# Turning x and y of most groups by DMA transposes instead of TensorE, in a pre-norm attention and FFN block

**Trace summary.** How to read it: one execution, slowest core, us unless ns; L and a number is a source line. 1 busy time by engine, 2 the same in 40 slices (tenths; PEclk the granted TensorE clock), 3 DMA queues, 4 the chain that set the end, 5 groups by cost and what they waited for, 6 DMA issues and landing times.

```text
span 473.7 us, 12042 instructions; the slowest of 8 cores (469.2 to 473.7 us)
## 1 busy us (share of the span) xinstructions
PE 412.8 (87%) x4410; PEld 286.0 (60%) x4410; DVE 415.6 (88%) x898; ACT 322.6 (68%) x950; POOL 312.3 (66%) x298
## 2 busy tenths in 40 slices
PE   0375989688979999999999999999999999789676
PEld 0263667357746885678657864786578655655332
DVE  4898869998999999999999999999999879989651
ACT  1454659978875698469847985689658964886311
POOL 3984014646885788567856795669656965865881
PEclk9996779879989999999999999999999999989998
DMA  6986302330115011501251024202320232000301
GB/s 182 269 159 187 84 2 52 77 94 4 41 46 139 3 41 46 151 35 25 50 140 59 14 56 114 89 2 68 91 68 2 68 78 80 1 3 1 91 22 66
DMA packets 22666, 33.20 MB, mean 70 GB/s; under 512 B 6656, under 2 KB 7680, under 8 KB 22608
## 3 DMA queue, kind: packets, MB, share of 16 engines
q1 hardware_dynamic: 20640, 32.26, 25.5%
q0 software_dynamic: 416, 0.17, 0.3%
q10 hardware_dynamic: 1552, 0.01, 0.2%
HBM read 15.64 MB, written 4.19 MB: 42 GB/s over the span
## 4 chain that ended last, share of the span: by engine, by line
PE 41%; DVE 23%; POOL 16%; issue 11%; ACT 6%; DMA 2%; SPq 1%; DVEq 0%; POOLq 0%; ACTq 0%
PE wide L507 26%; POOL msum L1115 3%; DVE prob L1413 3%; PE ps_loc L553 3%; POOL prob L1174 3%; DVE negm L1416 3%; PE ps_pt L538 3%; DVE prob_t L1431 2%; DMA stage<-L_attn_qkv_w 2%; POOL qk_s L1103 2%; POOL stage L1118 2%; DVE prob_t L1430 2%; PE ps_prev L521 2%; DVE xin L364 2%; PE wide L562 2%
## 5 line engine op out<-in xcount | busy, mean ns | idle before, releaser
L847 ACT ACTIVATE prob<-prob,ebias,scales 128x128 f32<-128x128 f32 x256 | 123.0, 490 | 10.7 <-DVE ebias L1418 10.6
L1174 POOL TENSOR_TENSOR prob<-prob,pinv 128x512 f32<-128x512 f32 x64 | 66.7, 1043 | 82.2 <-DVE pinv L1423 82.2
L507 PE MATMUL wide<-xT,wqk 128*128 128x256 f16 x768 | 94.6, 283 | 4.5 <-DVE wqk L384 4.1
L507 PEld LDWEIGHTS wide<-xT,wqk 128*128 128x128 f16 x768 | 77.2, 102 | 16.5 <-DVE wqk L384 4.1
L841 ACT ACTIVATE prob<-ps_prev 128x512 f32<-128x512 f32 x60 | 35.6, 593 | 52.1 <-PE ps_prev L524 51.8
L1103 POOL TENSOR_TENSOR qk_s<-qk_f,qk_s 128x512 f16<-128x512 f32 x32 | 38.4, 1201 | 29.9 <-DVE qk_s L1505 29.9
L847 ACT ACTIVATION_READ_ACCUMULATOR prob<-prob,ebias,scales 128x1 f32 x256 | 50.4, 197 | 0.0
L1413 DVE COPY_PREDICATED prob<-own_mask,ps_own 128x512 f32<-128x512 int32 x64 | 46.8, 730 | 3.3 <-ACT prob L839 1.6
L507 PE MATMUL wide<-wffn,yT 128*128 128x512 f16 x192 | 46.6, 395 | 0.3
L1430 DVE TENSOR_TENSOR prob_t<-ps_pt,prev_t 128x512 f32<-128x512 f32 x64 | 42.6, 666 | 4.3 <-PE ps_pt L538 4.0
L1416 DVE TENSOR_REDUCE negm<-prob 128x4 f32<-128x512 f32 x64 | 43.9, 686 | 2.2
(11 more groups left out here) (239 smaller groups left out, 928.7 us busy)
## 6 DMA issues: line engine op xcount, KB each, us to landing
q_st<-qk_s SPq DMA_DIRECT2D x96, 64.0 KB, 2.0
k_st<-qk_s SPq DMA_DIRECT2D x96, 64.0 KB, 2.0
xin<-L_attn_x SPq DMA_DIRECT2D x8, 512.0 KB, 4.6
stage<-L_attn_x SPq DMA_DIRECT2D x8, 512.0 KB, 4.3
y<-stage SPq DMA_DIRECT2D x16, 256.0 KB, 2.5
stage<-L_attn_qkv_w SPq DMA_DIRECT2D x4, 512.0 KB, 10.3
vals<-L_attn_qkv_w SPq DMA_DIRECT2D x1, 1024.0 KB, 17.3
prob_t<-L_attn_rkv_w SPq DMA_DIRECT2D x1, 512.0 KB, 12.6
```

The source lines that it names most:

```text
L507: mm = pe.matmul(outp, lhs(a, k), rhs(b, k), start=(t == 0), stop=(t == len(terms) - 1))
L847: ins = act.activation(prob[:, slot(g, s), h, :], prob[:, slot(g, s), h, :], ACT.Exp, scale=s_exp, bias=ebias[:, s % 2, h:h + 1], accum_ou ...
L1174: pool.tensor_tensor(prob[:, slot(g, s)], prob[:, slot(g, s)], pinv[:, s % 2].unsqueeze(2).to_broadcast([P, HQ, P]), ALU.mult).then_inc(no ...
```

**Old kernel.**

| what | before |
|---|---|
| time, three runs | 491.96, 492.58, 475.85 us (median 491.96) |
| the profiled execution: time, and span of its slowest core | 475.43 us, 473.7 us |
| spans of the eight cores | 469.2 to 473.7 us |
| mean granted TensorE clock, die 0 and die 1 | 0.955, 0.956 |
| TensorE busy (matmuls) | 412.8 us, 87% |
| VectorE busy | 415.6 us, 88% |
| ScalarE busy | 322.6 us, 68% |
| GpSimd busy | 312.3 us, 66% |
| q1 (SyncE's transfers), share of 16 DMA engines' span | 25.5% |
| x in, 512 KB, issue to landing | 4.6 us |
| y out, 256 KB, issue to landing | 2.5 us |
| one copy of a turned tile to `xT` or `yT` on ScalarE | 1.0 us |

**Computes.**

```python
def reference(x, ...):
    x = x + attention(layernorm(x))      # 16 heads of 32, window of 128, plus a latent path
    x = x + ffn(layernorm(x))
    return x

# attention(x), x: [B, 2048, 512]
q, k, v = split(x @ qkv_w + qkv_b)
local = local_attention(heads(q), heads(k), heads(v))      # the 128 keys up to the query
pooled = x.reshape(B, 64, 32, 512).mean(axis=2)
rq = x @ rq_w + rq_b;  rk, rv = split(pooled @ rkv_w + rkv_b)
remote = masked_softmax(rq @ rk.T * scale) @ rv @ rout_w + rout_b
gate = sigmoid(local @ gl_w + remote @ gr_w)
return (gate * local + (1 - gate) * remote) @ out_w + out_b

# ffn(x)
return x @ int4(kernel) + bias + (x @ a) @ b
```

**Change tried.** x of groups 2 to 7 and y of groups 0 to 4 are transposed by `dma_start_transpose` on SyncE's queue, straight from `xs` and `ys` to `xT` and `yT`, one transfer of 128 x 1024 float16 for each tile. x of groups 0 and 1 and y of groups 5 to 7 stay with TensorE and ScalarE. On SyncE the transposes of x stand at the head of a group's transfers, and those of y between the load of the residual and the stacking of q. The two PSUM banks of y's turns are gone from `RING`, and x's are left out for the later groups. On VectorE `values(g, 1)`, which evicts the second value block from PSUM, is put ahead of `norm_x(g)`.

```diff
@@ order of the PSUM banks @@
-        ("yt", 0, -2), ("yt", 1, -2), ("qk", 2, 1), ("gate", 0, -1), ("gate", 1, -1),
+        ("qk", 2, 1), ("gate", 0, -1), ("gate", 1, -1),
...
+X_BY_PE = 2
+Y_BY_PE = 3
...
@@ SyncE @@
+            def turn_x(g, j):
+
+                if X_BY_PE <= g + 1 < NG:
+                    after(sp, xlo, GT_TILES * (g + 1) + j + 1)
+                    after(sp, v_mm, GT_TILES * g)
+                    sp.dma_start_transpose(
+                        xT[:, 1 - g % 2, :, :, j * P:j * P + P].rearrange("p a k t -> p (a k) t"),
+                        xs[:, j].rearrange("p a d -> p (a d)")).then_inc(x_turned[j], 16)
+
+            def turn_y(g, j):
+
+                if is_group(g - 2) and not y_by_pe(g - 2):
+                    after(sp, ylo, GT_TILES * (g - 2) + j + 1)
+                    after(sp, ffn_mm, GT_TILES * (g - 2))
+                    sp.dma_start_transpose(
+                        yT[:, :, :, j * P:j * P + P].rearrange("p a k t -> p (a k) t"),
+                        ys[:, j].rearrange("p a d -> p (a d)")).then_inc(y_turned[j], 16)
...
             def body(g, p):
+                turn_x(g, 0), turn_x(g, 1)
                 if g >= 0:
                     load_rows(g)
-                load_residual(g), stack_qk(g), store(g, 0), store(g, 1)
+                load_residual(g), turn_y(g, 0), turn_y(g, 1), stack_q(g), store(g, 0), stack_k(g), store(g, 1)
...
@@ TensorE: qk @@
-                    after(pe, xtr_out, GT_TILES * (g + 2))
+                    if g + 1 < X_BY_PE:
+                        after(pe, xtr_out, GT_TILES * (g + 2))
+                    else:
+                        for j in range(GT_TILES):
+                            after(pe, x_turned[j], 16 * (g + 2 - X_BY_PE))
...
@@ TensorE: ffn @@
-                    after(pe, ytr_out, GT_TILES * (g - 2) + j + 1)
+                    if y_by_pe(g - 2):
+                        after(pe, ytr_out, y_turns(g - 2) + j + 1)
+                    else:
+                        after(pe, y_turned[j], 16 * (g - 1))
...
@@ TensorE: body @@
-                    lambda: (turn_y(g, 0), turn_y(g, 1), qk(g, 2), gates(g, 0), gates(g, 1)),
+                    lambda: (qk(g, 2), gates(g, 0), gates(g, 1)),
...
@@ VectorE: body @@
-                        lambda: (qk_high(g, 3), norm_x(g), values(g, 1)),
+                        lambda: (qk_high(g, 3), values(g, 1), norm_x(g)),
```

More of the change, by code:

```diff
@@ L74 @@
     ("out", 1, 0), ("ffn", 1, -1), ("yt", 0, 0), ("yt", 1, 0), ("ffn", 0, 0), ("ffn", 1, 0)]
+X_BY_PE = 2
+Y_BY_PE = 3
 BANKS = 4
-PER_GROUP = {kind: sum(k == kind for k, _, _ in RING) for kind, _, _ in RING}
+PER_GROUP = {kind: sum(k == kind for k, _, _ in RING) for kind, _, _ in RING + LAST_RING}
+PER_GROUP["yt"] = GT_TILES
 QK, Q, V, RQ, RKV, ROUT, M, RV, OUT, FFN = range(10)
@@ L270, in preln_block @@
             "xres_loaded", "q_stacked", "k_stacked", "y_stored", "xtr", "xtr_out"))
+        x_turned = [sem(f"x_turned{j}") for j in range(GT_TILES)]
+        y_turned = [sem(f"y_turned{j}") for j in range(GT_TILES)]
         qk_mm, qk_out, qk_hi, qk_lo, rq_mm, rq_out, v_mm, v_out, v_carried = map(sem, (
@@ L297, in preln_block @@
         ring_uses = [(kind, n, g + of) for g in range(-1, NG - 1) for kind, n, of in RING
-                     if 0 <= g + of < NG and (kind, g) != ("kv", -1)]
+                     if 0 <= g + of < NG and (kind, g) != ("kv", -1) and (kind != "xt" or g + of < X_BY_PE)]
         ring_uses += [(kind, n, NG - 1 + of) for kind, n, of in LAST_RING]
@@ L301, in preln_block, with y_by_pe, y_turns @@
         OFFSET = {kind: of for kind, _, of in RING}
+        OFFSET["yt"] = -2
+        def y_by_pe(gg):
+            return gg >= NG - Y_BY_PE
+        def y_turns(gg):
+            return GT_TILES * (gg - (NG - Y_BY_PE))
         def after(eng, s, n):
@@ L334, in ring_free @@
                 before, m, group = ring_uses[at]
-                pe.wait_ge(RING_OUT[before], PER_GROUP[before] * group + m + 1)
+                since = NG - Y_BY_PE if before == "yt" else 0
+                pe.wait_ge(RING_OUT[before], PER_GROUP[before] * (group - since) + m + 1)
         def kv_bank(g):
@@ L368, in norm_of_x @@
             for j in range(GT_TILES):
+                after(dve, x_turned[j], 16 * (g - X_BY_PE))
                 after(dve, xn1, GT_TILES * g + j + 1)
@@ L445, in stack, with stack_q @@
                                      qk_s[HD * h:HD * h + HD, part, chunks, :]).then_inc(loaded, 16)
-            def stack_qk(g):
+            def stack_q(g):
                 if is_group(g + 1):
@@ L451, in stack_qk, with stack_k @@
                     stack(q_st, (0, 0, 1), slice(0, NC), q_stacked, g)
+            def stack_k(g):
+                if is_group(g + 1):
                     after(sp, qk_lo, NC * (g + 1) + 4)
@@ L565, in turn_x @@
             def turn_x(g, j):
-                if is_group(g + 1):
+                if g + 1 < X_BY_PE:
                     after(pe, xlo, GT_TILES * (g + 1) + j + 1)
@@ L574, in pool_rows @@
                 if is_group(g + 1):
+                    after(pe, xlo, GT_TILES * (g + 2))
                     ring_free(pe, g, "pool")
@@ L731, in turn_y @@
             def turn_y(g, j):
-                if is_group(g - 2):
+                if is_group(g - 2) and y_by_pe(g - 2):
                     after(pe, ylo, GT_TILES * (g - 2) + j + 1)
@@ L858, in x_turned, with y_evicted @@
                         "p (a k t) -> p a k t", a=2, k=KC), ACT.Copy).then_inc(xtr_out, 1)
-            def y_turned(g, j):
-                if is_group(g - 2):
-                    after(act, ytr, GT_TILES * (g - 2) + j + 1)
+            def y_evicted(g, j):
+                if is_group(g - 2) and y_by_pe(g - 2):
+                    after(act, ytr, y_turns(g - 2) + j + 1)
                     after(act, ffn_mm, GT_TILES * (g - 2))
@@ L956, in body @@
                          lambda: (remote(g, 0), remote(g, 1)),
-                         lambda: (local(g - 1, q, 1), y_turned(g, 0), y_turned(g, 1)),
+                         lambda: local(g - 1, q, 1),
                          lambda: (latent_exps(g, 0), latent_exps(g, 1)),
@@ L1039, in last @@
                 remote(g, 0), local(g - 1, 1 - g % 2, 1), remote(g, 1), exps(*at(2)), take_prev(*at(3)), gates(g, 0)
-                gates(g, 1), y_turned(g, 0), exps(*at(3)), take_prev(*at(4)), y_turned(g, 1), latent_exps(g, 0)
+                gates(g, 1), y_evicted(g, 0), exps(*at(3)), take_prev(*at(4)), y_evicted(g, 1), latent_exps(g, 0)
                 latent_exps(g, 1), take_prev(*at(5)), exps(*at(4)), exps(*at(5)), take_prev(*at(6)), mixed(g, 0)
@@ L1043, in last @@
                 remote(g + 1, 0), remote(g + 1, 1), gates(g + 1, 0), local(g, g % 2, 1), gates(g + 1, 1)
-                y_turned(g + 1, 0), mixed(g + 1, 0), mixed(g + 1, 1), y_turned(g + 1, 1), y_turned(g + 2, 0)
-                y_turned(g + 2, 1)
+                y_evicted(g + 1, 0), mixed(g + 1, 0), mixed(g + 1, 1), y_evicted(g + 1, 1), y_evicted(g + 2, 0)
+                y_evicted(g + 2, 1)
             run(body, last)
@@ L1570, in norm_y @@
                     after(dve, xn2, n)
-                    after(dve, ytr, n - GT_TILES)
+                    if y_by_pe(g - 3):
+                        after(dve, ytr, y_turns(g - 3) + j + 1)
+                    else:
+                        after(dve, y_turned[j], 16 * (g - 2))
                     dve.tensor_copy(ys[:, j, 0, :], x2n[:, j, :]).then_inc(yhi, 1)
```

**Forecast.** TensorE was taken to bound the kernel: 11.7 us of transposes plus up to 4.7 us from the swap, a ceiling of about 16, cut to 15 by VectorE; about 60%, 9 us, off 475.85 us gave 467 us, range 457 to 484.

**After the run.** The kernel now needs 1.3% less time.

| | before | after |
|---|---|---|
| time | 475.85, 476.02 us | 470.78, 468.92, 469.43, 469.99 us |
| profiled execution, span of its slowest core | 473.7 us | 469.1 us |
| TensorE busy | 412.8 us | 406.0 us |
| VectorE busy | 415.6 us | 415.5 us |
| ScalarE busy | 322.6 us | 302.3 us |

The ratio is 0.9871, with a 95% interval of 0.9836 to 0.9906.

The account below looks back on a forecast made before the run.

Parts of the forecast that it names:

- Who sets the pace: Around the change: TensorE, busy 49.15 of 50.00 us, with VectorE at 47.46 us leaving about 2.5 us a group.
- What the removed transposes bring: Six groups of x and five of y: 11 turns of 1.06 us, 11.7 us of TensorE time.
- the ceiling of 15 us: Most the whole change could gain: about 16 us from both parts, made 15 by VectorE's limit of 2.5 us a group.
- What the swap brings: Second value block's eviction ahead of x's normalisation: ends TensorE's 0.78 us wait, up to 4.7 us over six groups.
- The transfers: 22 transfers of 256 KB on SyncE's queue: hidden if a transposing one takes under twice a plain one's 2.5 us.
- One reading behind it: SyncE's queue: y's stores end at 245.4 us, leaving 9.9 us for x's two transfers before 255.33 us.
- The rival: Transposing transfers take about 10 us, x's pair lands about 10 us late: some 500 us; slower by over 2%: 0.22.

**Why the prediction was right in its sign and wrong in its reason.**

The prediction said 467 us, and held a gain of over 2% for the likeliest; measured are 469.7 us, 1.3% faster. Lengths of a group below are the distance between the same VectorE operation in two groups that follow each other, as the median of the 8 cores. The swap is the second part of the change, the eviction of the second value block put ahead of the normalisation of x.

**Who sets the pace: wrong, and it is the step that failed.** The prediction said that TensorE sets the pace around the change, since it was busy 49.15 of 50 us, and that VectorE, at 47.46 us, leaves 2.5 us. In fact VectorE set it, at 48.93 us a group, with TensorE's own floor about 0.85 us below: when the transposes that the change removes were made twice instead, 2.1 us more work for TensorE, a group took 50.20 us, and with the swap alone it got 0.66 us shorter with every transpose still on TensorE. The 2.5 us were not spare. In the changed kernel, VectorE's idle time in a group is made of pieces like these (VectorE timeline):

```profile
224.06 0.69 DVE L1577 TENSOR_TENSOR stage<-wide,stage 128x512 f32<-128x512 f32 x1 [0.63 <-POOL stage L1162]
...
242.89 0.75 DVE L1591 SCALAR_TENSOR_TENSOR x<-wide,scales,stage 128x512 f32<-128x512 f32 x1 [0.62 <-PE wide L543]
```

Two waits make half of it, and the other half are gaps of up to 0.04 us ahead of short operations. TensorE's 49.15 us, on the other hand, held some air: with 2.1 us more work in a group it made the group only 1.27 us longer.

**What the removed transposes bring: the sum was too large, for another reason than the one given.** The prediction counted 11.7 us of TensorE time and took 60% of the ceiling of 15 us, 9 us in all. Measured are 6.1 us (475.85 to 469.7 us). In the middle groups the transposes bring 0: with the swap alone, and all transposes on TensorE, a group lasts 48.23 to 48.27 us, with the whole change 48.22 to 48.36 us. They do bring something in two groups. In group 1 it is 45.36 - 44.22 = 1.1 us, in the first two of its eight steps; what is late there was not traced. In group 6 it is 49.96 - 48.98 = 1.0 us. There is no group 8 whose x VectorE would have to normalise, so the swap alone changes nothing (49.96 us), and TensorE is the fuller engine by far, as the window of group 6 in the kernel before shows (length, then matmuls, weight loads, VectorE, ScalarE, GpSimd, clock, DMA share, GB/s):

```profile
347.29:397.25 49.96, 49.45 (x565) 34.62 (x563) 43.41 (x96) 38.64 (x123) 32.73 (x30) 1.00 0.24 64
```

**What the swap brings: right that it gains, wrong how.** The prediction counted 0.78 us of TensorE's wait in each group. The wait only got another name, for with the swap TensorE waits for ScalarE and for a later VectorE operation. The gain is that the normalisation of x, two operations on VectorE, starts 0.7 us later and so is held up less by GpSimd's work. The first operation took 1.50 us before and takes 0.83 us after, the second 1.37 us in both; that is 0.66 us a group, and 0.66 us is what the groups lost. **This is the main cause of the measured gain**: with the swap alone the kernel takes about 471.3 us, 3.8 us less than the kernel before beside it, out of the 6.1 us of the whole change. GpSimd's timeline (`msum` adds the gated difference to a sum, `qk_s` makes the low part of q or k) in the kernel before,

```profile
280.29 2.76 POOL L1125 TENSOR_TENSOR msum<-msum,stage 128x512 f32<-128x512 f32 x2
283.01 1.33 POOL L1103 TENSOR_TENSOR qk_s<-qk_f,qk_s 128x512 f16<-128x512 f32 x1
```

and in the changed one:

```profile
227.45 2.76 POOL L1169 TENSOR_TENSOR msum<-msum,stage 128x512 f32<-128x512 f32 x2
230.17 1.34 POOL L1147 TENSOR_TENSOR qk_s<-qk_f,qk_s 128x512 f16<-128x512 f32 x1
```

Before, VectorE's normalisation (281.84 to 284.63 us) lies beside both; after, it starts at 229.67 us, when the sums have 0.5 us to go. The ends line up to a hundredth: before, the first operation ends at 283.34 us and GpSimd's sums at 283.05 us, the second at 284.63 us and `qk_s` at 284.34 us; after, it is 230.50 and 230.21 us, 231.79 and 231.51 us. An operation of the normalisation that starts while GpSimd works on a tile ends 0.28 to 0.29 us after that GpSimd instruction does, in all 80 cases of the kernel before (groups 1 to 5, 8 cores), in all 80 of the changed one, and in every such case of the other kernels. One that starts beside no GpSimd work takes 0.53 us. The eviction, which reads PSUM, takes 0.74 us beside GpSimd's sums or without them. So the swap puts it into a time in which the normalisation would only have been held. With those sums cut to 1 of 128 rows of a tile, the two operations took 0.95 and 0.53 us, a mean of 0.74 us, which shows that GpSimd's work is what stretches them. The Trainium skill, page "SBUF — State Buffer", section "Who interferes with whom", gives a mechanism. It says that VectorE and GpSimd share a pair of SBUF ports, and an operation of VectorE such as a tensor_scalar between SBUF tensors can need it whole and be held until GpSimd's instruction ends. The trace agrees: the operations ended 0.28 us behind GpSimd's instruction, not at some share of their speed. No run here shows the port itself.

**The transfers: right.** The prediction said that the 22 transposing DMAs are hidden if they take less than twice the 2.5 us of a plain transfer. They landed in 2.8 and 3.1 us at the median, the slowest of core 6 in 5.4 us, and no wait for them appears among the longest. One reading behind it was off: y's stores do not end at 245.4 us, as SyncE has then only issued them, and they land some 2.5 us later. That changed nothing. The rival, 10 us each and 500 us in all, did not happen.

**What the prediction did not have: TensorE's clock.** The last group, up to its last mark, got 1.1 us longer with the change. Windows over it, changed kernel, core 6:

```profile
390.50:428.00 37.50, 32.91 (x342) 20.31 (x341) 34.37 (x64) 27.69 (x94) 26.00 (x23) 0.91 0.01 2
```

changed kernel, core 4:

```profile
388.20:422.10 33.90, 30.04 (x342) 19.34 (x341) 32.72 (x64) 27.47 (x94) 25.80 (x23) 1.00 0.01 2
```

kernel before, core 6:

```profile
397.20:432.80 35.60, 31.49 (x342) 19.85 (x341) 33.05 (x64) 27.58 (x94) 25.79 (x23) 0.95 0.01 3
```

The same 342 matmuls take 33.9, 35.6 or 37.5 us as the mean granted clock is 1.00, 0.95 or 0.91, that is, as the clock is at its lower level (1.2 GHz) for none, 3.4 or 6.8 us of that time. After the change six cores of eight stand at 0.91 and two at 1.00; before, seven at 0.95 and one at 0.91. Why the clock is low for longer after the change was not isolated. The 1.1 us are not there at the end of the kernel, for behind the last mark the changed kernel needs 39.3 us and the kernel before 40.9 us (medians of the cores). With the DMA transposes alone, without the swap, the clock falls in the middle too: in 14 of 32 middle groups TensorE, after a wait of 1.8 to 2.0 us for the eviction, runs at the lower level for 3.4 us, and such a group takes 50.6 us; in the other 18 the same wait leaves the clock at 1.00 and the group at about 48.9 us. In the whole change the swap takes that wait away, so the two parts of the change are worth more together than the sum of each alone.

The ledger by groups: the swap brings 0.4 us in group 0 and 0.6 to 0.7 us in groups 1 to 5, 3.7 us in all; the transposes 1.1 + 1.0 us in groups 1 and 6; from the last group's first mark to the end of the kernel it is another 0.5 us (76.4 to 75.9 us), whose cause was not traced. That is 6.3 us, beside 6.1 us measured. It can't be closer than that, as the ledger goes by median cores and the time by the slowest, and the time ahead of the first mark differs by 4 us between cores of one kernel (58.2 to 62.6 us before).

**What to carry to other kernels.**

Two engines that are both 95% busy or more can't be ranked by their busy shares: mark one operation of each round on each engine, and see which step of the round gets shorter. Doubling the work that a change would remove is a cheap test of what it can bring; here 2.1 us more cost 1.27 us, and 2.1 us less brought nothing until the other engine was made lighter, when it brought 0.9 us. An operation that takes 1.4 us in one place and 0.55 us for the same shape in another is a gain to be had by its place alone. Look at such operations one by one, not at their mean, and at what ends just before they do. Here it paid to put a VectorE operation that GpSimd doesn't hold, the read of a PSUM bank, ahead of one that it does.

**What the runs showed of the hardware that was not expected.**

- A VectorE tensor_scalar of 128 x 512 float32 between SBUF tensors took 0.53 to 0.55 us with no GpSimd work at its start. In the normalisation of x, started while GpSimd worked on a tile, it took 0.83 to 1.50 us and ended 0.28 to 0.29 us after GpSimd's instruction, in every middle group. The means of two, 1.44, 1.11, 0.91 and 0.74 us, are mixtures of such cases. One of 128 x 2 elements, 0.15 us alone, took 0.98 us beside GpSimd's first addition of tiles and ended 0.03 us after it. VectorE's read of a PSUM bank (`vals`) took 0.73 to 0.75 us in every kernel.
- TensorE's granted clock stood at its lower level for 3.4 us right behind a stretch of 2.9 us in which TensorE was busy 1.02 us, and 12 matmuls took 4.41 us instead of 2.75 us. This came in 14 of 32 middle groups with a wait of 1.8 to 2.0 us, and in none of the middle groups of the other kernels, where the wait at that place was at most 1.1 us.
- A DMA transpose of 128 x 1024 float16 inside SBUF landed in 2.8 to 3.1 us at the median. It held SyncE for 1.2 us at its issue (median of all), against 0.6 us for a plain load of 512 KB.
